# Layer-norm statistics in one go, late bias split, weights loaded one phase ahead, and final scatters behind the gathers, in a four-layer graph network on one core

## What was changed

Six edits. (1) The loads of `w_proj`, the columns, the bias rows and the two feed-forward matrices become `load_weights`, which the first phase calls for layer 0 after its last tile, the graph-attention layer for layer 1 at its start ahead of its node rows, and the third layer for itself as before (`L == 2`). (2) Each phase that loads them also waits for them at its end. (3) The split of the bias rows moves from the start of VectorE's program to the first tile's softmax step, and its six small DMAs on the sync engine to the same step. (4) `statistics` of the two norms of a transformer layer runs to its end at once, instead of as a background chain. (5) In the last layer no "store" stage stands before the unit after the last gather; those that would have come earlier are collected there. (6) The keys of the dense fallback, which does not run on this input, get a buffer of their own, as `w_ff` now holds weights then.

```diff
--- before.py
+++ after.py
@@ -343,6 +343,14 @@
             d = layers_d[L]
             sync.dma_start(cols[:, cg1:], d["cols"][:, cg1:]).then_inc(S["w_qkv"], 16)
             sync.dma_start(w_qkv[:], d["w_qkv"].rearrange("(k p) n -> p k n", p=P)).then_inc(S["w_qkv"], 16)
+
+        def load_weights(sync, L):
+            d = layers_d[L]
+            sync.dma_start(w_proj[:], d["w_proj"].rearrange("(k p) n -> p k n", p=P)).then_inc(S["w_main"], 16)
+            sync.dma_start(cols[:, 0:cg1], d["cols"][:, 0:cg1]).then_inc(S["w_main"], 16)
+            sync.dma_start(rows[:], d["rows"]).then_inc(S["w_main"], 16)
+            sync.dma_start(w_1, d["w1"].rearrange("(k p) n -> p k n", p=P)).then_inc(S["w_main"], 16)
+            sync.dma_start(w_2, d["w2"].rearrange("(k p) n -> p k n", p=P)).then_inc(S["w_main"], 16)
 
 
 
@@ -420,6 +428,7 @@
                         sync.dma_start(adjT_d[t], at_st[:, t % 3, :]).then_inc(S[f"adjT_moved_{t % 3}"], 16)
                     for stage, g in plan.get(t, []):
                         qkv_sync(sync, "first", 0, stage, g, 0)
+                load_weights(sync, 0)
                 sync.wait_ge(S["scattered"], 16 * T)
                 sync.dma_start(rec_at[:, 0:PAIRS, :], lists_d[0:PAIRS * P, :].rearrange("(t p) c -> p t c", p=P)).then_inc(S["reloaded_0"], 16)
                 sync.wait_ge(S["reloaded_0"], 16)
@@ -427,6 +436,7 @@
                 sync.wait_ge(S["diagonal"], 16)
                 sync.wait_ge(S["xq_stored"], 16 * T)
                 sync.wait_ge(S["w_qkv"], 32)
+                sync.wait_ge(S["w_main"], 16 * 5)
                 sync.wait_ge(S["x_landed_0"], 16 * 2)
                 sync.wait_ge(S["x_landed_1"], 16 * (PAIRS - 2))
                 for b in range(3):
@@ -706,7 +716,7 @@
                         block.scalar(idle)
             with ExitStack() as ph:
                 mask = sbuf("dense_mask", [P, NP], I32, ph)
-                kT = w_ff[:, 0:NP]
+                kT = sbuf("dense_keys_transposed", [P, NP], F32, ph)
                 vg = sbuf("dense_values", [P, T, P], F32, ph)
                 st = sbuf("dense_row_statistics", [P, 4], F32, ph)
                 qp = sbuf("dense_q_tile", [P, P], F32, ph)
@@ -914,7 +924,9 @@
 
                 entries = [(10 * g + o, stage, g) for g in range(PAIRS) for o, stage in mlp + [(lag + o, stage) for o, stage in after]]
                 entries.sort(key=lambda e: e[0])
-                plan = schedule(phase, [(step_at(g, tick - 10 * g), stage, g) for tick, stage, g in entries])
+                last_gather = max(gather_at)
+                plan = schedule(phase, [(max(step_at(g, tick - 10 * g), last_gather + 1 if stage == "store" else 0), stage, g)
+                                        for tick, stage, g in entries])
                 END = max(plan) + 1
 
                 def own_landed(engine, t):
@@ -963,27 +975,23 @@
                             if j == 0:
                                 load_own(t)
                     landed(sync, 0, 1)
-                    d = layers_d[L]
-                    sync.dma_start(w_proj[:], d["w_proj"].rearrange("(k p) n -> p k n", p=P)).then_inc(S["w_main"], 16)
-                    sync.dma_start(cols[:, 0:cg1], d["cols"][:, 0:cg1]).then_inc(S["w_main"], 16)
-                    sync.dma_start(rows[:], d["rows"]).then_inc(S["w_main"], 16)
-                    sync.dma_start(w_1, d["w1"].rearrange("(k p) n -> p k n", p=P)).then_inc(S["w_main"], 16)
-                    sync.dma_start(w_2, d["w2"].rearrange("(k p) n -> p k n", p=P)).then_inc(S["w_main"], 16)
+                    if L == 2:
+                        load_weights(sync, L)
                     if L == 1:
                         load_qkv_weights(sync, 2)
                     if L == 0:
                         sync.dma_start(g_wt[:], gat_d["wt"].rearrange("(k p) n -> p k n", p=P)).then_inc(S["w_gat"], 16)
                         sync.dma_start(g_wp[:], gat_d["wp"]).then_inc(S["w_gat"], 16)
                         sync.dma_start(g_rows[:], gat_d["rows"]).then_inc(S["w_gat"], 16)
-                    weights_landed(sync)
-                    sync.wait_ge(S["bias_parts"], L + 1)
-                    for k, part in enumerate((bias_hi, bias_mid, bias_lo)):
-                        for i in range(2):
-                            sync.dma_start(bias_3[k:k + 1, :, i * D:(i + 1) * D], part[0:1, :, :]).then_inc(S["bias_moved"], 16)
                     for u in range(END):
                         for t, j in gather_at.get(u, []):
                             if L == 2 and j == 0:
                                 load_own(t)
+                        if u == step_of["softmax", 0, 0]:
+                            sync.wait_ge(S["bias_parts"], L + 1)
+                            for k, part in enumerate((bias_hi, bias_mid, bias_lo)):
+                                for i in range(2):
+                                    sync.dma_start(bias_3[k:k + 1, :, i * D:(i + 1) * D], part[0:1, :, :]).then_inc(S["bias_moved"], 16)
                         if L == 1:
                             for stage, g in plan.get(u, []):
                                 if stage == "store_own":
@@ -1145,6 +1153,16 @@
                     bg = Chains()
                     chain_of, inverse_at = {}, {}
 
+                    def bias_parts():
+                        weights_landed(dve)
+                        dve.tensor_copy(bias_hi[:], rows[:]).then_inc(vec.sem, vec.one())
+                        dve.wait_ge(vec.sem, vec.n)
+                        dve.tensor_tensor(bias_rest[:], rows[:], bias_hi[:], ALU.subtract).then_inc(vec.sem, vec.one())
+                        dve.wait_ge(vec.sem, vec.n)
+                        dve.tensor_copy(bias_mid[:], bias_rest[:]).then_inc(vec.sem, vec.one())
+                        dve.wait_ge(vec.sem, vec.n)
+                        dve.tensor_tensor(bias_lo[:], bias_rest[:], bias_mid[:], ALU.subtract).then_inc(S["bias_parts"], 1)
+
                     def scores_of(t, j):
                         k, n = first_duo[t] + j, width(t, j)
                         landed(dve, t, j)
@@ -1241,12 +1259,10 @@
                                 dve.wait_ge(S["x_copied"], T0 + 2 * g + 2)
                             dve.tensor_tensor(xp, ps_w[:, 0, :].rearrange("p (i n) -> p i n", i=2), xp, ALU.add).then_inc(S["w0_free"], 1)
                             dve.wait_ge(S["w0_free"], k_out)
-                            chain_of["normalise", g] = bg.start(statistics(dve, xp))
+                            bg.complete(bg.start(statistics(dve, xp)))
                         elif stage == "normalise":
-                            bg.complete(chain_of[stage, g])
                             normalise(dve, xp, xn_use(phase, "turn", g))
                         elif stage == "qkv_normalise":
-                            bg.complete(chain_of[stage, g])
                             normalise(dve, xp, xn_use(phase, "qkv_turn", g), of=1)
                         elif stage == "residual":
                             dve.wait_ge(S["down"], 4 * (G0 + g) + 4)
@@ -1256,21 +1272,13 @@
                             dve.tensor_tensor(x2, ps_o[:, 1, :].rearrange("p (i n) -> p i n", i=2), xp, ALU.add).then_inc(S["o1_free"], 1)
                         elif stage == "qkv_norm":
                             x2_ready(dve, g)
-                            chain_of["qkv_normalise", g] = bg.start(statistics(dve, xp, of=1))
+                            bg.complete(bg.start(statistics(dve, xp, of=1)))
                         elif stage[:8] == "gat_tile":
                             t = 2 * g + int(stage[8])
                             dve.wait_ge(S["o0_full"], uses.no("o0", phase, stage, g))
                             dve.wait_ge(S["w_gat"], 48)
                             dve.tensor_tensor(xh_st[:, b, t % 2, D:], ps_o[:, 0, 0:GH], g_rows[:, 0:GH], ALU.add).then_inc(S["o0_free"], 1)
 
-                    weights_landed(dve)
-                    dve.tensor_copy(bias_hi[:], rows[:]).then_inc(vec.sem, vec.one())
-                    dve.wait_ge(vec.sem, vec.n)
-                    dve.tensor_tensor(bias_rest[:], rows[:], bias_hi[:], ALU.subtract).then_inc(vec.sem, vec.one())
-                    dve.wait_ge(vec.sem, vec.n)
-                    dve.tensor_copy(bias_mid[:], bias_rest[:]).then_inc(vec.sem, vec.one())
-                    dve.wait_ge(vec.sem, vec.n)
-                    dve.tensor_tensor(bias_lo[:], bias_rest[:], bias_mid[:], ALU.subtract).then_inc(S["bias_parts"], 1)
                     held = []
                     for u in range(END):
                         if u < len(steps):
@@ -1284,6 +1292,8 @@
                                 sums_of(*held.pop(0))
                             if kind == "softmax":
                                 chain_of["softmax", t] = bg.start(softmax(t))
+                                if t == 0:
+                                    bias_parts()
                             elif kind == "end":
```

(2 more changed lines are left out.)

## The program it belongs to

```python
def _L0_gnn_ref(x, adj, w_qkv, w_proj, b_proj, w1, b1, w2, b2, g1, be1, g2, be2):
    qkv = layer_norm(x, g1, be1) @ w_qkv            # DIM = 256, HEADS = 8, DIM_FF = 1024
    q, k, v = split(qkv.reshape(n, 3, HEADS, HEAD_DIM))
    scores = jnp.einsum('nhd,mhd->hnm', q, k) * SCALE
    scores = jnp.where(adj != 0, scores, -jnp.inf)
    attn = jax.nn.softmax(scores, axis=-1)
    x = x + jnp.einsum('hnm,mhd->nhd', attn, v).reshape(n, DIM) @ w_proj + b_proj
    ff = jax.nn.gelu(layer_norm(x, g2, be2) @ w1 + b1) @ w2 + b2
    return x + ff

def _L1_gnn_ref(x, adj, Wt, bt, Wa, ba, Wp, bp, gamma, beta):
    h = x @ Wt.T + bt                               # H = 64
    s = jax.nn.leaky_relu(h @ Wa.T + ba, negative_slope=0.2)
    w = jax.nn.softmax(jnp.where(adj > 0, s, NEG), axis=1)
    y = x + (w @ h) @ Wp.T + bp
    return gamma * (y - mean(y)) * jax.lax.rsqrt(var(y) + EPS) + beta
```

## Where the time went without the edit

| | |
|---|---|
| Time, median of 3 runs | 1994.13 us (1991.82 to 1997.74) |
| The profiled execution: time | 1998.74 us |
| The profiled execution: span | 1997.0 us |
| Mean granted TensorE clock | 0.857 of full speed |
| Busy: TensorE matmul, VectorE, GpSimd, ScalarE | 1433.0 (72%), 1375.2 (69%), 1005.3 (50%), 601.4 (30%) us |
| Moved by DMA | 358.48 MB, mean 180 GB/s, at most 377 GB/s in a slice of 1/40 of the span |

### Its profile

How to read it: one execution, slowest core, us unless ns; L and a number is a source line. 1 busy time by engine, 2 the same in 40 slices (tenths; PEclk the granted TensorE clock), 3 DMA queues, 4 the chain that set the end, 5 groups by cost and what they waited for, 6 DMA issues and landing times. The chain is left out here.

```text
span 1997.0 us, 21691 instructions
## 1 busy us (share of the span) xinstructions
PE 1433.0 (72%) x6500; PEld 1064.0 (53%) x6500; DVE 1375.2 (69%) x3617; ACT 601.4 (30%) x1081; POOL 1005.3 (50%) x1167
## 2 busy tenths in 40 slices
PE   3777204988788873999248887889881498778886
PEld 2544102766566662776126665666650276556765
DVE  5979309887988741766098878887611888798880
ACT  3655100433242311233104332343320043123421
POOL 1000445777676601344557667667215467766741
PEclk9989655899898996999659988999895598889888
DMA  9998155666665504343646667666216466665630
GB/s 360 372 377 320 48 186 156 203 182 181 192 193 167 174 7 131 121 168 136 243 153 205 199 184 221 192 194 211 80 53 213 146 193 181 175 192 174 196 91 11
DMA packets 126560, 358.48 MB, mean 180 GB/s; under 512 B 29076, under 2 KB 46744, under 8 KB 123096
## 3 DMA queue, kind: packets, MB, share of 16 engines
q0 software_dynamic: 68336, 223.81, 37.2%
q1 hardware_dynamic: 52872, 129.48, 18.0%
q10 hardware_dynamic: 5216, 3.58, 0.6%
HBM read 293.40 MB, written 63.39 MB: 179 GB/s over the span
## 5 line engine op out<-in xcount | busy, mean ns | idle before, releaser
L1306 POOL DMA_INDIRECT gathered_edges<-node_rows,neighbour_rows x693 | 703.7, 1015 | 214.4 <-issue 198.1
L1026 PE MATMUL ps_a<-gathered_edges,identity_f 128*128 128x256 f32 x882 | 321.8, 480 | 372.2 <-DVE gathered_edges L1192 273.9
L1026 PEld LDWEIGHTS ps_a<-gathered_edges,identity_f 128*128 128x128 f32 x882 | 177.7, 228 | 469.2 <-DVE gathered_edges L1192 291.3
L1060 PE MATMUL ps_w<-ff_input_transposed,w_and_w 128*128 128x256 f32 x1248 | 309.4, 405 | 8.6 <-ACT ff_input_transposed L287 8.6
L1072 PE MATMUL ps_o<-w_and_w,ff_hidden 128*128 128x256 f32 x1248 | 292.8, 387 | 0.0
L1060 PEld LDWEIGHTS ps_w<-ff_input_transposed,w_and_w 128*128 128x128 f32 x1248 | 256.2, 207 | 50.9 <-ACT ff_input_transposed L287 11.3
L1154 DVE TENSOR_TENSOR query_times_key<-gathered_edges 128x512 f32<-128x512 f32 (+1 forms) x441 | 269.7, 615 | 17.1 <-DMA gathered_edges<-node_rows,neighbour_rows 7.4
L1160 DVE TENSOR_REDUCE edge_scores<-query_times_key 128x16 f32<-128x512 f32 (+1 forms) x441 | 267.9, 609 | 2.5
L1192 DVE TENSOR_TENSOR gathered_edges<-gathered_edges,ps_q 128x512 f32<-128x512 f32 (+1 forms) x441 | 267.0, 606 | 3.4 <-ACT ps_q L1102 2.6
L1072 PEld LDWEIGHTS ps_o<-w_and_w,ff_hidden 128*128 128x128 f32 x1248 | 237.5, 193 | 40.5 <-issue 9.0
L263 POOL TENSOR_SCALAR reciprocal_deviation<-mean_and_variance 128x2 f32<-128x2 f32 x91 | 25.3, 278 | 462.7 <-DVE mean_and_variance L237 462.1
(11 more groups left out here) (169 smaller groups left out, 1859.2 us busy)
## 6 DMA issues: line engine op xcount, KB each, us to landing
adj_by_target<-adj_by_target_tile SPq DMA_DIRECT2D x26, 1664.0 KB, 13.6
node_rows<-kvq_to_store SPq DMA_DIRECT2D x52, 384.0 KB, 2.5
gathered_edges<-node_rows,neighbour_rows POOLq DMA_INDIRECT x693, 3.8
adj_transposed<-adj_transposed_tile SPq DMA_DIRECT2D x26, 416.0 KB, 13.2
adj_transposed_in<-adj_transposed SPq DMA_DIRECT2D x26, 416.0 KB, 3.2
own_rows_by_place<-kvq_to_store SPq DMA_DIRECT2D x26, 384.0 KB, 2.7
gathered_edges<-own_rows_by_place SPq DMA_DIRECT2D x26, 384.0 KB, 4.4
node_rows<-x_nodes SPq DMA_DIRECT2D x52, 128.0 KB, 2.7
```

The lines of the kernel that those rows point to most:

```text
L1026: pe.matmul(ps_a[:, 0:D], identf[:], ring[:, k % RING, 0, D:2 * D], start=(j == 0), stop=(j == duos[t] - 1)).then_inc(S["spread"], 1)
L1060: m = pe.matmul(ps_w[:, c % 2, j * 2 * P:(j + 1) * 2 * P], w_1[:, k, f * P:(f + 1) * P], h2T[:, k, :], start=(k == 0), stop=(k == KD - 1))
L1306: pool.indirect_dma_start(ring[:, k % RING, i, :], None, halves_d[table], bass.IndirectOffsetOnAxis(ap=nbr_row[:, t, c:c + 1], axis=0)).th ...
```

## On the chip

The kernel now needs 0.76% less time.

The changed kernel takes 1980.96 us (median of 7, 1974.61 to 1984.63) against 1994.82 us (median of 7) for the kernel before. The ratio is 0.9924, with a 95% interval of 0.9903 to 0.9945: about 15 us faster by the ratio, 13.9 us by the medians. The prediction had 1968 us and a range of 1948 to 1990.

A forecast was written before the change was run, and what follows sets the result against it. The prediction took VectorE to set the pace in the transformer layers, TensorE close behind. Its terms of -36, -11, +7, -3, +15 and +2 us summed to -26: about 1968 us, range 1948 to 1990.

The forecast's parts named there:

- The starts: First and second layer: VectorE starts with the first gather, then follows GpSimd's one gather per 1.25 us; 18 us each, -36.
- the earlier scores and own rows: Third layer: the first tile's scores move ahead of the weights' wait, about 6 us, and own rows are asked for earlier: -11.
- The premise: Transformer layers: VectorE sets the pace, 69% busy over the span, hardly an idle microsecond mid-layer, TensorE close behind.
- The statistics in one go: Norms: short waits of VectorE added, some of its waits for the deviation saved; 0 to +3 us, taken as +2.
- The graph-attention layer: 2.6 MB of weights go ahead of its node rows on the same queue, at 377 GB/s: +7 us.
- The stores: Third layer: -3 us around the tile with 24 slots; some 20 held-back stores delay the next deviation, +15 us.

## Afterwards

### Why the prediction had the sign right and the gain too large

**The main cause.** The kernel is faster because VectorE no longer stands in front of each transformer layer's weights before its first score. The wait before the bias split fell from 121.0 us to 5.6 us. The kernel before with the split moved behind the first tile's softmax, and nothing else, measured 0.9918 of the time before (0.9890 to 0.9947); with the weights loaded one phase ahead as well, 0.9879 (0.9856 to 0.9903), some 24 us. The other two edits, the statistics in one go and the stores behind the last gather, cost time: alone on the kernel before they measured 1.0072 (1.0048 to 1.0096), some 14 us more. Together the change gives 0.9924, 15 us where 26 us were forecast. The measured 1981 us lie inside the stated range, but in part by luck: two terms missed by 10 us and more in opposite ways.

**The starts.** The prediction gave the first two layers 18 us each, because VectorE would then run behind GpSimd's gathers. From the first gather to the first norm the first layer went from 69.5 to 54.6 us and the second from 69.6 to 53.7: 14.9 and 15.9 us, right in kind and 5 us short in sum. Of the 121 us of idle time 54 were the wait for the first rows and could not go, and waits for neighbour rows grew from 7.4 to 29.7 us. In the third layer, whose weights still load inside it, 11 us were forecast for the earlier scores and own rows; 71.0 went to 60.2 us, 10.8 us.

**The premise.** The prediction took VectorE to set the pace, with hardly an idle microsecond in the thick of a layer. The kernel before does not show that. Its three transformer layers, each from its first norm to near its end (us; then busy times of TensorE, its weight loads, VectorE, ScalarE and GpSimd; then the granted clock as a share of 2.4 GHz, the DMA share and GB/s), and VectorE's two longest waits in the second:

```profile
340.00:763.00 423.00, 345.42 (x1469) 272.32 (x1467) 316.76 (x766) 134.90 (x240) 254.23 (x263) 0.90 0.52 155
1039.00:1492.00 453.00, 383.69 (x1562) 289.57 (x1561) 331.30 (x814) 163.57 (x324) 268.97 (x287) 0.94 0.55 171
1586.00:1927.00 341.00, 280.09 (x1130) 217.38 (x1129) 293.66 (x694) 110.10 (x183) 232.41 (x234) 0.89 0.60 178
...
DVE x_nodes L1242 <- PE ps_w L1043: 55.6, 13, 10.0
DVE x_nodes L1256 <- PE ps_o L1072: 16.9, 10, 4.6
```

VectorE is busy 75%, 73% and 86% of these stretches and TensorE 82%, 85% and 82%. In the second layer VectorE stood still for 122 us, 72.5 us of them for TensorE's projection and feed-forward results. The two engines wait for each other, so an earlier start of VectorE alone need not be kept.

**What was not in the sum: a layer's lead can shrink behind its start.** From its first norm to its end the first layer became 7.7 us longer (423.0 to 430.7) and the second 5.9 us (453.8 to 459.7). The prediction had 2 us for anything of the kind, the price of the statistics, and this is its largest miss. The two layers lose it in different ways.

For the first layer the runs divide cleanly: four kernels with the weights loaded a phase ahead took 428.1 to 430.7 us for the stretch, four without took 422.3 to 423.5. The loss lies at its start: from the first norm to the fifth the four with them took 125.5 to 127.9 us, the four without 120.7 to 121.1 us. The four with them show a wait of 4.3 to 4.5 us of VectorE for the first pair's reciprocal deviation, the four without show none. This deviation on GpSimd, in the changed kernel and, below it, in the one with the loads back in their layers:

```profile
330.60 0.95 POOL L1316 DMA_INDIRECT gathered_edges<-node_rows,neighbour_rows  x1 [0.30 <-issue]
339.30 0.24 POOL L263 TENSOR_SCALAR reciprocal_deviation<-mean_and_variance 128x2 f32<-128x2 f32 x1 [7.75 <-issue]
...
323.97 0.95 POOL L1313 DMA_INDIRECT gathered_edges<-node_rows,neighbour_rows  x1 [0.30 <-issue]
332.36 0.57 POOL L263 TENSOR_SCALAR reciprocal_deviation<-mean_and_variance 128x2 f32<-128x2 f32 x1 [7.44 <-DVE mean_and_variance L237]
```

With the loads ahead GpSimd stood 7.0 to 7.8 us before it with no releaser named, though the variance was ready by then in all four (in the changed kernel 9.6 us before the deviation). Without them it stood 7.4 to 16.2 us, until the variance came. So no kernel has this deviation less than 7.0 us after the gather in front of it, and the same interval may lie hidden in the other four; where it comes from is open. In the second layer the changed kernel has its first deviation right behind a gather, with no such gap.

In the second layer the loads ahead are not the cause: with them, the split and nothing else the stretch took 449.7 us, less than the 453.8 before. There the kernels divide by the statistics, as told next.

**The statistics in one go** were priced at 0 to 3 us. With the chain put back in the changed kernel it measured 0.9897 against 0.9924, some 5 us less, with intervals that overlap. With the chain put back in a changed kernel whose stores were back in place it measured 0.9879 against 0.9910, 6 us less, and again the intervals overlap; the sign is likely, the size is not settled. Interleaved with edge work the statistics cost VectorE hardly a wait; in one go the wait ahead of the aggregates shows (0.7 us in all became 5.4 us), and VectorE is busy 9.0 us more with the same instructions. The second layer, with two norms to a pair, takes 456.0 to 462.7 us from first norm to end in one go and 449.7 to 455.2 us as a chain, though kernels with the same program in this stretch differ by up to 5.5 us; its longest pair takes 50.2 to 50.6 us in the four kernels with one go and 47.0 to 48.5 us in the four with a chain. The prediction also missed where the gain lies: at the last pair no edge work is left to carry a chain, and there one go saves 5 us (28.3 to 23.1 us), and at the third layer's longest pair, which it shortens by 2.2 to 2.9 us.

Part of such costs may be TensorE's clock. Two stretches of one pair in the changed kernel's second layer, close to alike in their work (us, busy times of the engines, then the granted clock as a share of 2.4 GHz):

```profile
1125.40:1158.60 33.20, 28.55 (x125) 22.04 (x125) 26.73 (x66) 14.08 (x27) 22.10 (x24) 1.00 0.65 192
1312.50:1347.10 34.60, 30.58 (x125) 22.91 (x124) 27.33 (x69) 14.07 (x27) 23.25 (x25) 0.95 0.60 190
```

The same 125 matmuls took 28.55 us with the clock at 2.4 GHz throughout and 30.58 us with a part of the stretch at 1.2 GHz, and the pair 1.4 us more, with 0.6 us more work on VectorE. No run shows that a shift of VectorE's work brings such a change of the clock about. From 273 to 290 us, at the first layer's start, TensorE had no matmul and the granted clock was 0.50, which is 1.2 GHz. That agrees with the Trainium skill, "TensorE: Matmul & The Clock Gate", Part 1, by which the engine is throttled unless it is active. How much of each loss is the clock's was not separated.

**The graph-attention layer** was to pay 7 us for the 2.6 MB of weights ahead of its node rows, and did: the first half of the rows had landed 19.0 us after the layer's first issue instead of 11.5 us, and with the loads moved back into the layers the stretch to the second layer's first gather went from 215.0 to 207.6 us (205.7 before the change). It fits the Trainium skill, "DMA: Bandwidth & Descriptors", Queues, rings and completion order: on each DMA engine the descriptors of a ring are consumed in ring order.

**The stores** were to give 3 us at the tile with 24 neighbours and to cost 15 us at the end. The mechanism was right, the sizes were not: 20 stores took GpSimd from 1900.1 to 1926.4 us, so the deviation behind them came 13.4 us after its variance, but VectorE had other work until 1920.8 and then waited only 6.67 us. From the second-last norm of the third layer to its last (norm 11 to norm 12) it went from 30.9 to 38.3 us, 7.4 us and not 15. The longest pair gained 1.3 to 1.9 us by the stores. With the stores back in place the kernel measured 0.9910 against 0.9924, and with the statistics a chain 0.9879 against 0.9897: 3 and 4 us less, each within the noise. By these times the net price is 3 to 4 us, by the two stretches some 6; the forecast had 12.

**The sum.** From the first gather on, the two profiled executions differ by -14.9 +7.7 +9.3 -15.9 +5.9 +0.2 -10.8 -0.2 +7.4 -5.2 = -16.5 us, and the first phase, by chance, by +2.5 us; that is the 14 us between the spans. Against the forecast of -26 us the starts of the first two layers gave 5.2 us less and that of the third 0.2 us less, the stretch to the second layer's gather cost 9.3 us and not 7, the first two layers lost 13.6 us behind their first norm where 2 us were forecast for the statistics, and the third layer behind its first norm cost 2.0 us (7.4 us near the end, less the 5.2 us that the statistics give there) where 12 us were forecast for the stores. The last two misses, +11.6 and -10 us, nearly cancel.

### What to carry to other kernels

A wait for data that stands ahead of all other work of an engine on the path is worth moving first, by itself: here the move of four instructions behind the first softmax gave some 16 us alone and 25 us beside two other edits, and the earlier loads 4 to 8 us on top, net of some 7 us by which another phase got its inputs later. What such a start gains need not be kept in full: price the first stretch by what feeds it (here GpSimd's gathers), not by the idle time, and compare the stretch behind it. The busy share over the whole span does not tell which engine sets the pace in a stretch; read the waits there. Here, statistics that rode between other instructions of VectorE were cheaper there, and paid in one go at the last pair, where nothing was left to carry them; no kernel here joins the two.

### What was not expected of the hardware

Ahead of the aggregate of a norm's statistics VectorE stood still some 0.1 us on average when nothing stood between it and the statistics it depends on: 5.4 us over 91 aggregates instead of 0.7, and 52 of the 91 were changed. In the first layer GpSimd stood 7.0 to 7.8 us before the first deviation in four kernels, with its last gather issued and the variance ready, and the trace names nothing that it waited for. The granted clock over a whole pair was 1.00 in some stretches and 0.95 in others, and the same 125 matmuls took 28.55 or 30.58 us with it, far from the kernel's start. The first phase, not touched by most edits, varied from 267.1 to 273.4 us between kernels; two single profiles compared by their spans alone can be off by up to 6 us for that reason, beside an effect of 15 us.
